# Two fused attention stages on one core: scores in PSUM banks of their own, and a second stage with its pieces in another order

## The chip, the core and the metric

The kernel runs on one core of a Trainium2 chip. The metric is the device time of one launch in microseconds; less is better. TensorE (PE) multiplies, VectorE (DVE), ScalarE (ACT) and GpSimd (POOL) do the elementwise work, and SyncE (SP) issues nearly all transfers of the part that is changed.

## The reference, cut to what matters

`x` and `ctx` are 16 batches of 256 tokens by 256 features. Everything is float32.

```python
# layer 0a: cross attention, 16 heads of width 16
q, k, v = layernorm(x) @ Wq.T + bq, ctx @ Wk.T + bk, ctx @ Wv.T + bv
x = x + softmax(q @ k.T / 4) @ v @ Wo.T + bo
# layer 0b: a block of its own on z = layernorm(x)
h = rmsnorm(z) * ln1;  q, k, v = h @ wqkv.T      # 16 query heads, 4 key heads, rotary embedding
z = z + causal_softmax(q @ k.T / 4) @ v @ wo.T
h = rmsnorm(z) * ln2;  top-2 of 8 experts by softmax(h @ gate.T), each silu(h @ w1.T) * (h @ w3.T) @ w2
out = x + (z + weighted sum of the experts)
```

## The kernel before, in words

The program has six parts one after the other: `project_and_attend` (**stage 1**, the cross attention up to the attended values), `attend_again` (**stage 2**: the output projection of stage 1, the layer norm, the causal attention, the residual `r`, the normed `h2` and the router's logits), then `route`, `dispatch`, `experts` and `combine`, which the change does not touch.

Stages 1 and 2 are software pipelines written out by hand. The outer loop is `for u in ...`: call one turn of it a **pass**. Inside are eight **steps** `p = 0..7`. One pass works on several batches at once: it computes the scores of batch u+2 (two heads in each step), the weights of batch u (two heads in each step), and it scatters the single pieces of work of other batches, called **items** here, over the steps. Every engine has its own list of what it does in which step, and executes it strictly in that order; semaphores tie the lists together. Stage 1 has batches 0..15 and passes -4..16; the first two passes that have scores (-2 and -1) have no weights yet, and the last ones have no projections or scores any more.

What PE does with a head: `score` multiplies q by k (two matmuls into one PSUM bank), VectorE's `maximum` reduces that bank to the row maxima; the maxima are transposed (`turn`), negated and copied by four small transfers (`relay`) into two more rows of `qs`. `weight` multiplies the other way round with those rows, into another bank, and ScalarE's `exponential` reads it; in stage 2 GpSimd's `select` then applies the causal mask. `weigh` multiplies four heads with v; `sums` transposes the result and `normalise` (VectorE) divides.

The q and k of a batch go to heads' places by **relayout**: twelve transfers of 128 or 64 KB, issued by SP one after the other. PE waits for all twelve of batch u+2 at the start of step 0 of pass u (`qk_in`), before that pass's first score.

PSUM has eight banks. Before the change both stages split them so: a **ring** `ps1` of 4, used in turn by scores *and* all items, `ps2` of 3 for weights, 1 for `weigh`. `number()` gives every score and item its number n in the order in which PE makes them; n takes bank n % 4, and PE waits (`free`) until number n-4 has been read and released. So a score waits for the reader of an item four numbers earlier, and everything behind it on PE waits too.

```python
def free(eng, n):
    if n >= RING:
        eng.wait_ge(ring_used[n % RING], n // RING)
```

The items of stage 2, by PE: `a` transposes the attended values of stage 1, `o` projects them (VectorE `add_x` reads it, then `measure` takes the moments), `z` transposes the layer norm, `p0` and `p1` project q, k, v of its two token tiles (ScalarE `values`, VectorE `rope`, GpSimd `rope_sum` follow), `q` and `k` transpose the rotated q and k (ScalarE `high` and VectorE `low` split them into two parts), `a2` and `o2` do for this attention what `a` and `o` did for the first, `h` transposes h2 and `l` multiplies by the gate. GpSimd's `scale` makes z itself in two instructions (L795).

SP's list in a pass u of stage 2 is, in this order: `load(u+7)`, `relayout(u+3)`, `relay(u+1)`, `store(u-2)`. `load(n)` has only two input buffers, so it waits until PE has transposed `a` of batch n-2:

```python
def load(n):
    k = n % LOADED
    if n >= LOADED:
        ready(sp, item_at["a", n - LOADED])
    sp.dma_start(a[k][:], ...).then_inc(a_in[k], 16)
    if n >= LOADED:
        sp.wait_ge(biased, n - LOADED + 1)
```

Of the kernel before, what the change touches and what calls it, by code (L numbers as in the profile page):

```python
# [10 lines left out]
ALU = mybir.AluOpType  # L11
# [3 lines left out]
P = 128  # L15
# [71 lines left out]
def project_and_attend(nc, dram, const):  # L87
# [4 lines left out]
    RING = 4  # L92
    EXPS = 3
# [8 lines left out]

    score_at, turn_at, sums_at, proj_at = {}, {}, {}, {}

    def number():
        n = 0
        for u in range(-4, B + 1):
            for p in range(HP):
                if p == 1 and 0 <= u + 1 < B:
                    turn_at[u + 1], n = n, n + 1  # L110
                if 0 <= u + 2 < B:
                    score_at[u + 2, 2 * p], score_at[u + 2, 2 * p + 1], n = n, n + 1, n + 2
# [9 lines left out]
    with ExitStack() as ctx:  # L122
# [29 lines left out]
        o = [sb(f"o{r}", [P, TC, NH, HD]) for r in range(2)]  # L152
        ps1 = [banks.take([P, 2 * S]) for r in range(RING)]
# [8 lines left out]
        qk_in = some("qk_in", SLOTS)  # L162
        ring_ready, ring_used = some("ring_ready", RING), some("ring_used", RING)
# [24 lines left out]
        with nc.Block() as block:  # L188
# [243 lines left out]
            def _(pe):  # L432
                def score(u, h, first):
# [5 lines left out]
                    out = ps1[n % RING]  # L439
# [3 lines left out]
                    return nc.tensor.matmul(out[:, S:2 * S], qa[:, P:S], ka, start=True, stop=True).then_inc(ring_ready[n % RING], 1)  # L443
# [14 lines left out]
                def pair(u, p):  # L458

                    scored, weighed = 0 <= u + 2 < B, 0 <= u < B  # L460
                    if p == 0 and scored:
# [3 lines left out]
                    if scored and weighed:  # L465
# [8 lines left out]
                    elif scored:  # L474
# [8 lines left out]
                def turn(u):  # L483
                    n = turn_at[u]
                    used(pe, score_at[u, NH - 1])
# [92 lines left out]
def attend_again(nc, dram, const):  # L578
# [5 lines left out]
    RING = 4  # L584
    EXPS = 3
# [12 lines left out]
    FIRST, LAST = -5, B + 1  # L598
# [5 lines left out]
    def number():  # L604
        n = 0
        for u in range(FIRST, LAST + 1):
            for p in range(HP):
                if p == 1 and 0 <= u + 1 < B:
                    turn_at[u + 1], n = n, n + 1
                if 0 <= u + 2 < B:  # L610
                    score_at[u + 2, 2 * p], score_at[u + 2, 2 * p + 1], n = n, n + 1, n + 2
                if p == 3 and 0 <= u - 1 < B:
                    sums_at[u - 1, 1], n = n, n + 1
                if p == 7 and 0 <= u < B:
                    sums_at[u, 0], n = n, n + 1
# [1134 lines left out]
```

## Time and profile before

| | us |
|---|---|
| median of 3 runs | 1577.09 (1574.47 to 1578.47) |
| the profiled execution | 1565.81 |
| its span, first to last instruction | 1564.1 |
| stage 1, first projection to last `sums` | about 29 to 389 |
| stage 2, first `a` to its end | about 405 to 900 |
| router, dispatch, experts, combine | about 900 to 1564 |
| mean granted TensorE clock | 0.864 of full speed |
| busy share of the span | PE 72%, DVE 43%, ACT 33%, POOL 29% |

A row of the timeline gives the start, the duration, the engine, the line in the kernel, the operation with output and input, how many instructions were merged, and in brackets the idle time of that engine before it with what ended it. A row of the waits gives total, times and longest. A row of the windows gives for a stretch the busy time of each engine, the granted clock (1.00 is 2.4 GHz, 0.50 is 1.2 GHz), the busy share of the transfer engines and GB/s. A busy PE is not PE at its peak: matmuls are pipelined, and an item's successor starts about 0.08 us before the end that the row gives.

### The profile page before, as it was taken

Reading aid. Unit: us, or ns where it says so; the run is one execution under the profiler, and the core shown is the slowest. Engines: PE = TensorE matmul, PEld = TensorE weight load, DVE = VectorE, ACT = ScalarE, POOL = GpSimd, SP = SyncE. Lnnn points to the kernel's source line nnn. Section 1 sums busy time; section 2 is a strip of 40 time slices with the busy share of each in tenths; the row PEclk is TensorE's granted clock in tenths of the full one; section 3 lists DMA queues with packets and bytes.
Section 4 is the critical chain, followed back from the end, with each engine's and each line's share of the span. In section 5 each row is a group of like instructions: output and inputs, shape, how many; then the busy total and the mean of one; then the engine's idle time right before and its main releaser. Section 6 shows DMA issues by size and latency. Waiting matters only on the chain. (4 is left out here: it accounts for less than half of the span.)

```text
span 1564.1 us, 24271 instructions
## 1 busy us (share of the span) xinstructions
PE 1124.8 (72%) x7380; PEld 745.7 (48%) x7381; DVE 665.1 (43%) x2134; ACT 518.4 (33%) x1115; POOL 457.2 (29%) x734
## 2 busy tenths in 40 slices
PE   2789999997367887787778710029999999999500
PEld 1556666664245555555556500016666666666300
DVE  4467777782344756566666122001111111111233
ACT  1136666666012544444455400002222222222100
POOL 3211111100433657465645304730000000000276
PEclk9779999999565989999999755559999999999855
DMA  9938878770253443353523183421111111111265
GB/s 319 144 74 124 124 124 123 97 97 30 86 87 69 66 95 81 80 97 59 83 54 68 35 318 119 152 83 40 47 47 40 47 47 44 43 47 47 75 197 179
DMA packets 123391, 148.08 MB, mean 95 GB/s; under 512 B 16928, under 2 KB 98720, under 8 KB 123296
## 3 DMA queue, kind: packets, MB, share of 16 engines
q1 hardware_dynamic: 101520, 108.10, 34.6%
q10 hardware_dynamic: 15632, 22.02, 3.9%
q0 software_dynamic: 6144, 16.79, 3.2%
q8 instruction: 48, 0.79, 0.2%
q14 instruction: 47, 0.39, 0.1%
HBM read 57.72 MB, written 44.04 MB: 65 GB/s over the span
## 5 line engine op out<-in xcount | busy, mean ns | idle before, releaser
L1562 PE MATMUL psum<-experts_w,p_xT 128*128 x576 | 261.3, 597 | 0.9 <-ACT p_xT L1515 0.5
L1629 POOL DMA_INDIRECT p_y<-ys,rows x64 | 65.8, 1028 | 457.6 <-PEq L1606 438.4
L285 DVE TENSOR_REDUCE s_mx<-psum 128x2 f32<-128x512 f32 x256 | 165.5, 687 | 78.8 <-PE psum L443 78.8
L1496 DVE TENSOR_TENSOR p_g<-psum,p_sg 128x512 f32<-128x512 f32 x72 | 49.8, 692 | 345.2 <-PE psum L1562 345.2
L865 DVE CUSTOM_DVE_ANT_0 s_masked_scores<-psum,mask 128x256 f32<-128x256 f32 x256 | 107.4, 420 | 146.6 <-PE psum L1102 146.6
L378 ACT ACTIVATE s_w<-psum 128x512 f32<-128x512 f32 x256 | 139.6, 596 | 76.3 <-PE psum L456 76.3
L1562 PEld LDWEIGHTS psum<-experts_w,p_xT 128*128 128x128 f32 x576 | 104.8, 192 | 105.8 <-issue 105.8
L1009 ACT ACTIVATE s_w<-psum 128x384 f32<-128x384 f32 x256 | 112.1, 491 | 118.1 <-PE psum L1115 116.3
L772 POOL TENSOR_SCALAR_AFFINE_SELECT s_w<-s_w 128x256 f32<-128x256 f32 x256 | 100.4, 411 | 145.6 <-ACT s_w L1009 144.6
L1572 PE MATMUL psum<-experts_w,p_gT 128*128 x576 | 136.4, 380 | 0.8 <-ACT p_gT L1509 0.8
L1572 PEld LDWEIGHTS psum<-experts_w,p_gT 128*128 128x128 f32 x576 | 104.1, 191 | 12.5 <-issue 1.5
L1101 PE MATMUL psum<-s_ks,s_qs 48*128 48x256 f32 x256 | 83.1, 391 | 37.3 <-DVE s_qr L929 11.5
L1539 PE MATMUL psum<-ident,p_x 128*128 128x128 f32 x144 | 27.8, 275 | 105.7 <-DMA p_x<-xs 105.7
L442 PE MATMUL psum<-s_ks,s_qs 48*128 48x256 f32 x256 | 82.1, 353 | 30.0 <-DVE s_kl L323 10.0
L1191 PE MATMUL psum<-s_wo,s_aT 128*128 128x256 f32 x256 | 84.4, 488 | 24.5 <-DVE s_ql L936 23.1
L1515 ACT COPY p_xT<-psum 128x256 f32<-128x256 f32 x72 | 26.8, 372 | 203.1 <-PE psum L1539 203.1
L1539 PEld LDWEIGHTS psum<-ident,p_x 128*128 128x128 f32 x144 | 20.3, 142 | 143.9 <-issue 143.9
L1101 PEld LDWEIGHTS psum<-s_ks,s_qs 48*128 48x128 f32 x256 | 49.1, 203 | 78.4 <-issue 30.3
L455 PE MATMUL psum<-s_qs,s_ks 50*128 50x256 f32 x256 | 81.8, 349 | 4.7 <-ACT s_w L378 4.7
L1509 ACT COPY p_gT<-psum 128x512 f32<-128x512 f32 x72 | 42.1, 585 | 129.7 <-PE psum L1548 129.7
L1409 POOL DMA_INDIRECT xs<-p_h,rows x64 | 62.6, 977 | 72.3 <-DMA p_h<-h 53.7
L1114 PE MATMUL psum<-s_qs,s_ks 50*128 50x256 f32 x256 | 79.9, 372 | 2.9 <-ACT s_w L1009 2.9
(187 smaller groups left out, 2345.5 us busy)
## 6 DMA issues: line engine op xcount, KB each, us to landing
s_qs<-s_qh SPq DMA_DIRECT2D x128, 128.0 KB, 4.4
xs<-zero ACTq DMA_DIRECT2D x1, 9216.0 KB, 35.9
p_x<-xs SPq DMA_DIRECT2D x72, 128.0 KB, 2.0
ys<-p_y SPq DMA_DIRECT2D x72, 128.0 KB, 1.7
s_x<-in_x SPq DMA_DIRECT2D x32, 256.0 KB, 3.3
s_qs<-s_ql SPq DMA_DIRECT2D x64, 128.0 KB, 4.6
s_ks<-s_kh SPq DMA_DIRECT2D x64, 128.0 KB, 6.6
experts_w<-in_w ACTq DMA_DIRECT2D x8, 1024.0 KB, 14.0
```

The lines of the kernel that those rows point to most:

```text
L285: nc.vector.tensor_reduce(mx[u % 2][:, :, col(h)], ps1[n % RING][:].rearrange("p (c k) -> p c k", k=S), AX.X, ALU.max).then_inc(ring_used[ ...
L378: nc.scalar.activation(w[h // 4][:, h % 4, :], ps2[n % EXPS][:], ACT.Exp, scale=SCALE).then_inc(exp_done, 1)
L442: return nc.tensor.matmul(out[:, 0:S], qa[:, 0:P], ka, start=True, stop=True)
L455: return nc.tensor.matmul(out[:, 0:S], ka[:, 0:P], qa, start=True, stop=True)
L772: nc.gpsimd.affine_select(out=view, in_=view, compare_op=ALU.is_ge, fill=0.0, base=0, pattern=[[0, 2], [1, P]], channel_multiplier=-1).the ...
L865: nc.vector.tensor_tensor_reduce(masked_scores[n % RING][:, 0:S], ps1[n % RING][:, 0:S], const["mask2"][:], 1.0, -3.0e38, ALU.add, ALU.max ...
L1009: nc.scalar.activation(w[h // 4][:, h % 4, :], ps2[n % EXPS][:, 0:W2], ACT.Exp, scale=SCALE).then_inc(exp_done, 1)
L1101: return nc.tensor.matmul(out[:, 0:S], qa[:, P:S], ka, start=True, stop=True)
L1114: return nc.tensor.matmul(out[:, 0:S], ka[:, 0:P], qa, start=True, stop=True)
L1191: mm = nc.tensor.matmul(ps1[m % RING][:, t * D:(t + 1) * D], src[:, cc, t * P:(t + 1) * P], tile[:, cc, :], start=(cc == 0), stop=(cc == D ...
L1562: mm = nc.tensor.matmul(out[:], xT[s][:, c, :], w13[:, e, c, half * FF:(half + 1) * FF], start=(c == 0), stop=(c == DC - 1))
L1572: mm = nc.tensor.matmul(py[s][:], gT[s][:, f, :], w2[:, e, f, :], start=(f == 0), stop=(f == FC - 1))
```

## The change

In **both stages** scores leave the ring. They get banks `ps0` (`SCORES`: 3 in stage 1, 2 in stage 2), numbers and two counting semaphores of their own; a score waits only for the maximum of the score 3 (or 2) before it. The ring keeps the items: 2 banks in stage 1, 3 in stage 2. The weights' banks fall from 3 to 2 in both. Stage 1's order of work stays as it was on every engine.

In **stage 2** the order of the items changes on PE, VectorE, ScalarE and GpSimd, the passes run from -6 to 18 in place of -5 to 17, z is made by ScalarE (`centre`, two activations with scale and bias) instead of GpSimd, for which GpSimd computes two more small columns, and SP's list in a pass becomes `relay(u+1)`, `load(u+8)`, `relayout(u+3)`, `store(u-2)`.

```diff
 # stage 1 (stage 2 likewise with SCORES = 2, RING = 3, EXPS = 2)
-    RING = 4
-    EXPS = 3
+    SCORES = 3
+    RING = 2
+    EXPS = 2
...
                 def maximum(u, h):
                     n = score_at[u, h]
-                    ready(dve, n)
-                    nc.vector.tensor_reduce(mx[u % 2][:, :, col(h)], ps1[n % RING][:].rearrange("p (c k) -> p c k", k=S),
-                                            AX.X, ALU.max).then_inc(ring_used[n % RING], 1)
+                    dve.wait_ge(scored, n + 1)
+                    nc.vector.tensor_reduce(mx[u % 2][:, :, col(h)], ps0[n % SCORES][:].rearrange("p (c k) -> p c k", k=S),
+                                            AX.X, ALU.max).then_inc(score_used, 1)
...
                     if first:
-                        free(pe, n)
+                        if n >= SCORES:
+                            pe.wait_ge(score_used, n - SCORES + 1)
...
 # stage 2: numbers of the ring, (step, item, batch)
+                for at, table, key, b in ((0, item_at, "o", u + 5), (1, turn_at, None, u + 1), (1, item_at, "z", u + 4),
+                                          (2, item_at, "o2", u - 2), (3, sums_at, 1, u - 1), (3, item_at, "q", u + 3),
+                                          (3, item_at, "k", u + 3), (4, item_at, "p0", u + 4), (5, item_at, "l", u - 3),
+                                          (5, item_at, "a2", u - 1), (6, item_at, "p1", u + 4), (6, item_at, "a", u + 6),
+                                          (7, sums_at, 0, u), (7, item_at, "h", u - 2)):
...
 # stage 2, SP
-                    if LOADED <= u + 7 < B:
-                        load(u + 7)
+                    if 0 <= u + 1 < B:
+                        relay(u + 1)
+                    if LOADED <= u + 8 < B:
+                        load(u + 8)
                     if 0 <= u + 3 < B:
                         relayout(u + 3)
-                    if 0 <= u + 1 < B:
-                        relay(u + 1)
...
 # stage 2, GpSimd scale(n)
-                    for t in range(TC):
-                        ins = nc.gpsimd.tensor_scalar(z[n % KEPT][:, t, :], x1[n % KEPT][:, t, :], mv[:, t, 0:1], sc[k][:, 1, t:t + 1],
-                                                      ALU.subtract, ALU.mult)
-                    ins.then_inc(z_out, 1)
+                    nc.gpsimd.tensor_tensor(sc[k][:, 6, :], mean, const["neg_one"][:, 0:TC], ALU.mult).then_inc(scaled, 1)
+                    pool.wait_ge(scaled, 8 * n + 3)
+                    nc.gpsimd.tensor_tensor(sc[k][:, 7, :], sc[k][:, 6, :], sc[k][:, 1, :], ALU.mult).then_inc(scaled, 1)
...
 # stage 2, VectorE, now ahead of the step's two maxima: normalise(u - 1, 0) in step 0, add_x in 1, add_z in 3,
 # rope(u + 4, 1) in 7; behind them: measure in 2, normalise(u - 1, 1) in 3, low in 4, logits and rope(u + 4, 0) in 5, norm in 6
+                        if p == 4 and 0 <= u + 3 < B:
                             low("q", u + 3)
                             low("k", u + 3)
...
 # stage 2, ScalarE, in step 6
+                def centre(n):
+                    k = n % 2
+                    act.wait_ge(scaled, 8 * n + 4)
+                    if n >= KEPT:
+                        used(act, item_at["o2", n - KEPT])
+                    for t in range(TC):
+                        ins = nc.scalar.activation(z[n % KEPT][:, t, :], x1[n % KEPT][:, t, :], ACT.Identity, bias=sc[k][:, 7, t:t + 1],
+                                                   scale=sc[k][:, 1, t:t + 1])
+                    ins.then_inc(z_out, 1)
...
 # stage 2, PE
-                        if p == 1 and 0 <= u + 5 < B:
-                            pe.wait_ge(a_in[(u + 5) % LOADED], 16 * ((u + 5) // LOADED + 1))
-                            turn_in("a", a[(u + 5) % LOADED], u + 5)
+                        if p == 6 and 0 <= u + 6 < B:
+                            pe.wait_ge(a_in[(u + 6) % LOADED], 16 * ((u + 6) // LOADED + 1))
+                            turn_in("a", a[(u + 6) % LOADED], u + 6)
```

Two places show the new order. The first is SP in a middle pass of stage 2, before (s_a<-q1o and s_x<-in_x are `load`, the twelve from s_qh, s_ql, s_kh and s_kl are `relayout`, s_nmh and s_nml are `relay`, r and h are `store`):

```order
L707 DMA s_a<-q1o 128x2x256 [waits s2_ring_ready0]
L710 DMA s_x<-in_x 128x2x256 [waits s2_biased]
L725 DMA s_qs<-s_qh 16x4x512 [waits s2_ring_used1,s2_head_ready]
L725 DMA s_qs<-s_qh 16x4x512
L725 DMA s_qs<-s_ql 16x4x512 x2
L725 DMA s_qs<-s_qh 16x4x512 x2
```

and in the changed kernel:

```order
L742 DMA s_qs<-s_nmh 1x8x256 [waits s2_ring_used2]
L742 DMA s_qs<-s_nml 1x8x256
L742 DMA s_qs<-s_nmh 1x8x256
L742 DMA s_qs<-s_nml 1x8x256
L715 DMA s_a<-q1o 128x2x256 [waits s2_ring_ready0]
L718 DMA s_x<-in_x 128x2x256 [waits s2_biased]
L733 DMA s_qs<-s_qh 16x4x512 [waits s2_ring_used0,s2_head_ready]
L733 DMA s_qs<-s_qh 16x4x512
L733 DMA s_qs<-s_ql 16x4x512 x2
L733 DMA s_qs<-s_qh 16x4x512 x2
```

The relay is now ahead of the load; the load still stands ahead of the relayout, and the `a` that it waits for is another one (the next places). The second place is PE between two steps of a middle pass of stage 2. Before, the transpose of `a` (s_a) stands in step 1, behind a `weigh` (s_w), ahead of that of the rotated q and k:

```order
L1163 MATMUL psum<-s_w,s_v 32x256 x4
L1163 MATMUL psum<-s_w,s_v 32x128 x4
L1183 MATMUL psum<-ident,s_a 128x128 x4
L1210 MATMUL psum<-ident,s_qk 128x128 x4
L1215 MATMUL psum<-ident,s_qk 64x128 x2
```

and in the changed kernel it stands at the end of step 6, behind `p1`, ahead of the first score and weight of step 7:

```order
L1219 MATMUL psum<-s_wqkv,s_zT 128x384 x2
L1203 MATMUL psum<-ident,s_a 128x128 x4
L1121 MATMUL psum<-s_ks,s_qs 128x256
L1134 MATMUL psum<-s_qs,s_ks 128x256
L1122 MATMUL psum<-s_ks,s_qs 128x128
L1135 MATMUL psum<-s_qs,s_ks 128x128
```

So `a` moved from the second step to the seventh. Behind it there come only the second head of step 7, one `weigh`, one `sums` and `h`, and then the next pass begins.

## Rows read from the trace of the kernel before

**Rows 1.** Windows: a pass of stage 1 with scores and no weights, middle of stage 1.

```profile
60.00:84.00 24.00, 17.50 (x68) 12.38 (x67) 13.70 (x26) 3.11 (x7) 3.33 (x4) 0.71 0.88 120
...
200.00:219.00 19.00, 17.93 (x169) 11.99 (x168) 14.55 (x31) 11.92 (x25) 3.33 (x4) 1.00 0.82 123
```

**Rows 2.** Windows: start and middle of stage 2.

```profile
444.00:470.00 26.00, 17.89 (x68) 11.44 (x69) 14.27 (x78) 2.64 (x6) 7.35 (x12) 0.63 0.35 67
...
655.00:682.00 27.00, 21.27 (x186) 14.93 (x186) 16.85 (x86) 12.25 (x30) 16.26 (x31) 0.94 0.39 85
```

**Rows 3.** Timeline of PE in stage 1, one middle pass: scores that waited.

```profile
207.98 0.38 PE L442 MATMUL psum<-s_ks,s_qs 48*128 48x256 f32 x1 [0.33 <-DVE s_ql L323]
...
213.25 0.38 PE L442 MATMUL psum<-s_ks,s_qs 48*128 48x256 f32 x1 [0.49 <-DVE s_kl L323]
...
218.18 0.35 PE L442 MATMUL psum<-s_ks,s_qs 48*128 48x256 f32 x1 [0.24 <-DVE s_v L335]
```

**Rows 4.** Timeline of PE in stage 1, first passes with and without scores.

```profile
47.39 1.89 PE L529 MATMUL psum<-s_cT,s_wk 128*128 128x256 f32 x8
...
63.58 0.41 PE L442 MATMUL psum<-s_ks,s_qs 48*128 48x256 f32 x1 [2.05 <-DVE s_ql L323]
...
64.14 3.50 PE L529 MATMUL psum<-s_cT,s_wk 128*128 128x256 f32 x8
```

**Rows 5.** Timeline of stage 1: high k on ScalarE; PE after a transfer, a weight that waited.

```profile
210.69 0.84 ACT L407 ACTIVATE s_kh<-psum,s_bk 128x256 fp32r<-128x256 f32 x2 [1.05 <-PE psum L529]
...
347.72 0.35 PE L442 MATMUL psum<-s_ks,s_qs 48*128 48x256 f32 x1 [1.68 <-DMA s_ks<-s_kl]
...
363.55 0.39 PE L455 MATMUL psum<-s_qs,s_ks 50*128 50x256 f32 x1 [0.64 <-ACT s_w L378]
```

**Rows 6.** Waits of PE from 520 to 800 us: first and last of nine rows.

```profile
PE psum L1191 <- DVE s_ql L936: 17.5, 10, 1.8
...
PE psum L1210 <- DVE s_z L945: 1.2, 1, 1.2
```

**Rows 7.** Timeline of PE: first scores of passes -2, 0, 8 and 13 of stage 2.

```profile
444.36 0.58 PE L1101 MATMUL psum<-s_ks,s_qs 48*128 48x256 f32 x2 [6.03 <-DMA s_ks<-s_kl]
...
494.09 0.33 PE L1101 MATMUL psum<-s_ks,s_qs 48*128 48x256 f32 x1
...
706.55 0.39 PE L1101 MATMUL psum<-s_ks,s_qs 48*128 48x256 f32 x1
...
833.08 0.35 PE L1101 MATMUL psum<-s_ks,s_qs 48*128 48x256 f32 x1 [0.44 <-issue]
```

**Rows 8.** Timeline of SP in stage 2: first and last issue of a relayout, a load, a later relayout.

```profile
433.12 1.29 SPq L725 DMA_DIRECT2D s_qs<-s_qh  x2
...
439.56 1.23 SPq L725 DMA_DIRECT2D s_ks<-s_kl  x2
447.79 0.38 SPq L707 DMA_DIRECT2D s_a<-q1o  x1
...
504.52 1.29 SPq L725 DMA_DIRECT2D s_qs<-s_qh  x2
```

**Rows 9.** Timeline of PE in stage 2, a middle pass: one of each item at full clock.

```profile
603.33 0.63 PE L1183 MATMUL psum<-ident,s_a 128*128 128x128 f32 x4 [1.28 <-DVE s_z L945]
603.79 0.60 PE L1210 MATMUL psum<-ident,s_qk 128*128 128x128 f32 x4
604.23 0.38 PE L1215 MATMUL psum<-ident,s_qk 128*64 128x128 f32 x2
...
606.97 1.97 PE L1191 MATMUL psum<-s_wo,s_aT 128*128 128x256 f32 x8 [1.75 <-DVE s_ql L936]
...
609.47 0.86 PE L1163 MATMUL psum<-s_w,s_v 128*32 128x256 f32 x16
...
611.81 1.56 PE L1199 MATMUL psum<-s_wqkv,s_zT 128*128 128x384 f32 x4
...
622.54 1.03 PE L1223 MATMUL psum<-s_gate,s_hT 128*128 128x8 f32 x8 [0.82 <-DVE s_qr L929]
```

More of the change, by code:

```diff
@@ L152, in project_and_attend @@
         o = [sb(f"o{r}", [P, TC, NH, HD]) for r in range(2)]
+        ps0 = [banks.take([P, 2 * S]) for r in range(SCORES)]
         ps1 = [banks.take([P, 2 * S]) for r in range(RING)]
@@ L162, in project_and_attend @@
         qk_in = some("qk_in", SLOTS)
+        scored, score_used = one("scored"), one("score_used")
         ring_ready, ring_used = some("ring_ready", RING), some("ring_used", RING)
@@ L642, in attend_again @@
         st, mv = sb("st", [P, TC, 6]), sb("mv", [P, TC, 2])
-        sc = [sb(f"sc{s}", [P, 6, TC]) for s in range(2)]
+        sc = [sb(f"sc{s}", [P, 8, TC]) for s in range(2)]
         qc, qr = ([sb(f"{n}{t}", [P, GROUPS, KW]) for t in range(TC)] for n in ("qc", "qr"))
@@ L653, in attend_again @@
         nml = [sb(f"nml{r}", [NH, S], F32R) for r in range(2)]
-        masked_scores = [sb(f"masked_scores{r}", [P, S + P]) for r in range(RING)]
+        masked_scores = [sb(f"masked_scores{r}", [P, S + P]) for r in range(SCORES)]
         w = [sb(f"w{g}", [P, 4, W2]) for g in range(QUADS)]
@@ L662, in attend_again @@
         h2 = [sb(f"h2{r}", [P, TC, D]) for r in range(2)]
+        ps0 = [banks.take([P, 2 * S]) for r in range(SCORES)]
         ps1 = [banks.take([P, 2 * S]) for r in range(RING)]
@@ L673, in attend_again @@
         qk_in = some("qk_in", SLOTS)
+        scored, score_used = one("scored"), one("score_used")
         ring_ready, ring_used = some("ring_ready", RING), some("ring_used", RING)
@@ L974, in _ @@
                     for p in range(HP):
+                        if p == 0 and 0 <= u - 1 < B:
+                            normalise(u - 1, 0)
+                        if p == 1 and 0 <= u + 5 < B:
+                            add_x(u + 5)
+                        if p == 3 and 0 <= u - 2 < B:
+                            add_z(u - 2)
+                        if p == 7 and 0 <= u + 4 < B:
+                            rope(u + 4, 1)
                         if 0 <= u + 2 < B:
@@ L1097, in score @@
                     ka = ks[k][r0:r0 + 3 * HD, h // GROUP, :]
-                    out = ps1[n % RING]
+                    out = ps0[n % SCORES]
                     if first:
-                        free(pe, n)
+                        if n >= SCORES:
+                            pe.wait_ge(score_used, n - SCORES + 1)
                         return nc.tensor.matmul(out[:, 0:S], qa[:, P:S], ka, start=True, stop=True)
-                    return nc.tensor.matmul(out[:, S:S + P], qa[:, 0:P], ka[:, 0:P], start=True, stop=True).then_inc(ring_ready[n % RING], 1)
+                    return nc.tensor.matmul(out[:, S:S + P], qa[:, 0:P], ka[:, 0:P], start=True, stop=True).then_inc(scored, 1)
                 def weight(u, i, first):
@@ L1675, in _ @@
                 n = 0
-                for name, value in (("neg_half", -0.5), ("eps", EPS), ("inv_d", 1.0 / D), ("ident", 0.0), ("ones", 1.0), ("before", 1.0),
+                for name, value in (("neg_half", -0.5), ("neg_one", -1.0), ("eps", EPS), ("inv_d", 1.0 / D), ("ident", 0.0), ("ones", 1.0), ("before", 1.0),
                                     ("mask2", 0.0), ("zero", 0.0)):
```

175 lines of the change are left out of this document (81 added, 94 removed).

## The prediction

> **What bounds the kernel now.** The page's busy times (the table above) name TensorE, with 72% of the span, but as an average over parts with other limits. The windows separate them. In the middle of stage 1 PE is busy 17.9 of 19 us at the full clock, so at most a twentieth can be won there; VectorE is busy 14.6 and ScalarE 11.9 [rows 1]. In the middle of stage 2 PE is busy 21.3 of 27 us and VectorE 16.9 [rows 2]: nobody is full, so the order and its waits set the pace. At the start of stage 2 PE has the clock at 0.63. The change reaches nothing behind stage 2.
>
> The timeline shows what those waits are. In stage 1 three scores in each pass wait for VectorE's reader of an item (low q, low k, v) that holds their bank of the ring: 0.33 + 0.49 + 0.24 = 1.06 us [rows 3]. In the two passes that have scores and no weights yet the same waits are about 2 us each, and behind them the next projection runs at half clock: 3.50 us for eight matmuls that take 1.89 at full clock [rows 4]. In stage 2 the waits of PE from 520 to 800 us are nine rows, the longest and the shortest of which are shown [rows 6]; together they are 59 us in 10 passes. All are for VectorE's reader of a ring entry.
>
> **Passes of stage 2.** Measured at the first score of a pass [rows 7], passes -2 and -1 take (494.09 - 444.36) = 49.7 us together, passes 0 to 7 (706.55 - 494.09) = 212.5, passes 8 to 12 (833.08 - 706.55) = 126.5.
>
> **Stage 1, the waits that go.** With banks of their own, a score waits for the maximum three scores earlier. VectorE has finished that one at every step of the middle pass that I followed, by 0.1 us or more. The items' ring of 2 asks that the item two before is released; the tightest place is k, which now waits for low q, and it is released as PE gets there. So the three waits go. Each also cost the overlap of a matmul with the one before, 0.11 us: 1.06 + 0.33 = 1.39 us in each of 12 passes, 16.7 us. In passes -2 and -1, three waits of 2 us and most of three half-clock projections (1.6 us each) go, at most 10.8 us per pass; VectorE's own 13.7 us of work [rows 1] and the remaining half clock leave about 7: 14 us for two.
>
> **Stage 1, the wait that comes.** Weights have two banks: a weight now waits for the exponential two heads earlier. Beside projections the exponentials are done by then, except in step 6, where `high k` (0.84 us [rows 5]) holds ScalarE back: 0.3 us in 12 passes, 3.6 us. In the last four passes no projection lies between two steps. With three banks a weight already waited 0.64 us in every second step there [rows 5]; with two, the second weight of a step waits for the first exponential of that step's predecessor and the next: I take 0.4 us for each of 16 pairs of steps, 6 us, between 2 (if the `weigh` between steps covers half) and 12. Stage 1 together: -16.7 - 14 + 3.6 + 6 = -21 us, between -30 and -10.
>
> **Stage 2, PE without waits.** Followed from the first score of a pass, with the durations of [rows 9] and 0.61 us for two heads' scores and weights: seven pairs of heads 4.3; o and o2 1.97 each; two p 1.56 each; three `weigh` 0.86 each; q and k 0.98; l 1.03; sums, z, a2 and a 0.63 each; turned maxima 0.38 like k. That is 18.9, less 15 overlaps of 0.08, plus 0.35 where p1 must wait for rope of p0: 18.0 us to the end of the transpose of `a`. Then the last pair, one weigh, sums and h: a pass would be 20.7 us, against 26.6 before. VectorE (17 us) keeps up, because its readers of the ring now stand ahead of the maxima. The ring of 3 asks for the item three before, which has been read everywhere but at p1. Two score banks are enough as VectorE is less than a step behind. z by ScalarE: two activations, 0.84 us by the like of [rows 5], in its step 6, where it is idle; GpSimd loses two large instructions and gains two tiny ones. ScalarE's cover is the 1.6 us of p1 on PE; without it, 0.8 us would be added. Both lie off the path: nothing.
>
> **Stage 2, the wait that comes.** SP issues in order. In pass u it must get through load(u+8) before relayout(u+3), and load(u+8) waits for `a` of batch u+6, which PE now transposes in step 6, 18.0 us into the pass. Before, it waited for step 1. The relayout cannot be early, then: SP sees `a` at once and needs about 1.1 us for the two loads (0.38 for the first [rows 8], as much for the second, and the gaps), and from the first issue of the relayout to PE's first score it was 444.36 - 433.12 = 11.2 us when PE waited for nothing else [rows 7, 8]: 6.4 us to the start of the last two issues and 4.8 behind it. Before, a relayout started at 504.5, over 12 us ahead of its reader, and hid. Now 18.0 + 1.1 + 11.2 = **30.3 us is the least that a pass can take**, where PE has 20.7 us of work. PE stands still for almost 10 us in every pass.
>
> [...]
>
> **The clock behind the pause.** After the 6 us pause of [rows 7] PE's clock stood at 0.63 on average over the next 26 us [rows 2], and one projection at half clock costs 3.50 - 1.89 = 1.6 us more [rows 4]. Between 0 (the clock comes back at once) and 5 us (o, z, the weigh and o2 all at half clock) I take 2.6 per pass, one and a half projections. A full pass is then 32.9 us.
>
> Early passes lack items: pass 0 has no o2, l, a2, h of earlier batches and is held by VectorE's 17 us instead: 29.5; pass 1 30.4; pass 2 31.9; passes 3 to 7 32.9 each. Sum 256.3 against 212.5: **+43.8 us**. Passes -2 and -1: 28.8 each, 57.6 against 49.7: +7.9. From pass 8 on no load stands in the way (u+8 is 16), and the relayout starts when VectorE's low q is done, by the same count in the new order 12.5 us into the pass: 12.5 + 11.2 = 23.7, and 1.6 for the clock: 25.3 for three passes, 23.3 and 21.3 for the two with fewer items, 120.5 against 126.5: -6.0. Start of the stage: the same chain up to the first relayout, +1. Last passes: two weight banks cost a little, fewer ring waits give some back, +1. Stage 2: +43.8 + 7.9 - 6.0 + 2 = +48 us.
>
> **Sum.** -21 + 48 = +27 us. The profiled execution took 1565.8 us, so 1593 by its own time; the median of the runs shown is 1577.1, 11 us above the profiled one, and on that base the prediction is 1577 + 27 = **1604 us**, 1.7% slower.
>
> **The rivals.** *The clock holds.* If TensorE is back at 2.4 GHz right after each pause, 26 us fall away in the ten long passes and 8 in the five others: 27 - 34 = -7, 1570 us. For it: in stage 1 a 1.68 us pause was followed by matmuls at full clock [rows 5]. Against it: every longer pause shown here was followed by half clock. 0.13. *The relayout isn't held*, and the kernel is faster: the mechanism is the same list of SP, its place load(u+8), L715. It decides if `a` is transposed before low q is done, 12.5 us into the pass; then passes 0 to 7 take 24.5 us like later ones: 196 against 212.5, and passes -2 and -1 48 against 49.7. Stage 2 gives -16.5 - 1.7 - 6 + 2 = -22, the whole -43: 1534 us. For it: all the ring waits do go. Against it: `a` is written in step 6, and PE and SP both keep their order. 0.06. *The pause costs more*: half clock over most of each pass, 5 us for 2.6, as in the first passes of stage 2 [rows 2, 7], and stage 1's last passes at their bound: 27 + 24 + 6 = +57, 1634 us. 0.13. *The change does nothing in stage 1* (VectorE becomes the bound as soon as scores run free): -6 instead of -21, 1619 us. 0.08.
>
> **How the numbers follow.** The forecast has 0.60. The range takes the bounds of the clock (26 us down to 10, up to 20) and of stage 1 (9 down, 11 up) together, and reaches over most of the first and third rivals: 1566 to 1635 us. A measurement of this kernel can tell 0.3%, about 5 us, from no change. Faster by more than that: the second rival, over half of the first, and a little of the forecast's lower tail, 0.18. Within it: 0.07. Slower: 0.75.
>
> **What would show it.** Right: PE's waits for s_ks (relayout) at the first score of passes -2 to 7 of 8 to 12 us each, and about 3 us in passes 8 to 12; SP's wait at L715 for the transpose of `a` is the longest of SP's in stage 2; passes 3 to 7 32 to 34 us apart; hardly any wait of PE for low q, low k or v in stage 1, whose two first score passes shrink from 24 to 17 us; 0.5 in the clock behind each pause; waits of weights for exponentials in the last passes of stage 1. Wrong: passes of stage 2 of 30 us with the clock at 1.00, or under 25 us with no wait for s_ks, or stage 1 no shorter than before.

## Result and profile after

| | us |
|---|---|
| before, beside these runs, median of 12 | 1575.53 (1569.16 to 1586.23) |
| changed, median of 12 | 1591.49 (1580.69 to 1599.19) |
| ratio, 95% interval | 1.0092 (1.0062 to 1.0122) |
| the profiled execution, span | 1592.14, 1590.4 |
| mean granted TensorE clock | 0.833 (before 0.864) |

The kernel is 0.9% slower; 1604 was forecast. The medians differ by 16 us and the two profiled executions by 26, because the profiled execution of before is shorter than any of its twelve runs. What follows compares profiles with profiles, stage by stage. The first `a` of stage 2 is transposed at 381.57 us (before 404.78), the last logits of stage 2 start at 928.98 (before 903.10): **stage 1 is 23.2 us shorter and stage 2 49.1 us longer** (forecast 21 and 48). The same stage differs between executions too: the old stage 2 takes 498.3 us here, from the first `a` to the last logits, and 506.9 in the profile of `e3_stage1_alone` below, which has the same code there. So some 9 us of the 49.1 lie in a short execution of before, and the ratios of the runs weigh more than a difference of two profiles.

The windows of the changed kernel: first score passes and the middle of stage 1, first pass of stage 2, one of its later passes. They answer to [rows 1, 2].

```profile
60.00:84.00 24.00, 19.12 (x117) 13.53 (x116) 21.82 (x44) 6.54 (x15) 6.68 (x8) 1.00 1.09 159
182.00:200.00 18.00, 18.00 (x176) 12.42 (x174) 14.86 (x32) 12.34 (x27) 3.50 (x5) 1.00 0.83 143
420.00:451.00 31.00, 18.31 (x62) 11.38 (x62) 13.91 (x77) 3.63 (x8) 5.49 (x11) 0.56 0.30 56
...
728.46:755.08 26.62, 22.94 (x193) 16.62 (x194) 17.87 (x86) 13.58 (x33) 13.87 (x31) 0.88 0.36 64
```

In stage 1 VectorE has 21.8 us of work in the first 24 (13.7 before) at the full clock, and in the middle PE is busy the whole time: the waits for low q, low k and v [rows 3, 4] are gone. In stage 2 PE does less in each microsecond than before. The waits of PE say why, first in stage 2 (from 400 us on), then in stage 1; columns are total, times, longest:

```profile
PE psum L1121 <- DMA s_ks<-s_kl: 124.6, 16, 11.7
PE psum L1121 <- DVE s_mx L874: 6.9, 16, 0.8
PE psum L1219 <- DVE s_qr L935: 3.2, 9, 0.7
...
PE psum L460 <- ACT s_w L382: 7.4, 14, 0.7
...
PE psum L447 <- DVE s_mx L289: 2.9, 3, 1.1
```

The nine rows of 59 us in 10 passes [rows 6] have given way to one large one: the first score of each pass waits for the relayout. PE's first scores of passes 0, 7, 8 and 9 (L1121), then PE and SP at the end of pass 4:

```profile
481.03 0.58 PE L1121 MATMUL psum<-s_ks,s_qs 48*128 48x256 f32 x1 [11.69 <-DMA s_ks<-s_kl]
...
696.24 0.58 PE L1121 MATMUL psum<-s_ks,s_qs 48*128 48x256 f32 x1 [8.26 <-DMA s_ks<-s_kl]
...
728.46 0.58 PE L1121 MATMUL psum<-s_ks,s_qs 48*128 48x256 f32 x1 [9.78 <-DMA s_ks<-s_kl]
...
755.08 0.38 PE L1121 MATMUL psum<-s_ks,s_qs 48*128 48x256 f32 x1 [3.36 <-DMA s_ks<-s_kl]
```

```profile
622.83 0.60 PE L1203 MATMUL psum<-ident,s_a 128*128 128x128 f32 x4
...
623.46 0.36 SPq L715 DMA_DIRECT2D s_a<-q1o  x1
623.87 0.47 SPq L718 DMA_DIRECT2D s_x<-in_x  x1
624.44 1.29 SPq L733 DMA_DIRECT2D s_qs<-s_qh  x2
...
631.58 1.23 SPq L733 DMA_DIRECT2D s_ks<-s_kl  x2
...
634.92 0.58 PE L1121 MATMUL psum<-s_ks,s_qs 48*128 48x256 f32 x1 [9.07 <-DMA s_ks<-s_kl]
...
635.96 3.70 PE L1211 MATMUL psum<-s_wo,s_aT 128*128 128x256 f32 x8
```

The transpose of `a` ends at 623.43; 0.03 us later the load goes out, 1.0 us after that the relayout, 10.5 us after that the first score runs, and the projection behind it takes 3.70 us where it takes 1.99 at full clock. This is the chain of the prediction. SP's wait at L715 is 125.9 us in 12 times, the longest 23.0. SP waits as long in total for the negated maxima at L742 (130.7 us in 16 times, the longest 10.5), but those waits end before `a` is transposed (the last relay of this pass went out at 611.94 us), so they hold nothing up here.

The last two batches of stage 1 have weights alone; call them its **tail**. They answer to the third of [rows 5]:

```profile
325.63 1.07 PE L460 MATMUL psum<-s_qs,s_ks 50*128 50x256 f32 x2 [0.64 <-ACT s_w L382]
...
326.85 1.93 PE L506 MATMUL psum<-s_w,s_v 128*32 128x256 f32 x16
...
331.24 1.06 PE L460 MATMUL psum<-s_qs,s_ks 50*128 50x256 f32 x2 [0.69 <-ACT s_w L382]
```

```profile
336.00:350.00 14.00, 12.63 (x76) 6.37 (x76) 0.68 (x2) 6.24 (x12) 0.00 (x0) 0.50 0.00 1
```

The same work before lies behind the last turn of maxima at 360.09 us:

```profile
360.09:374.09 14.00, 11.56 (x128) 6.46 (x126) 2.16 (x6) 11.76 (x23) 0.00 (x0) 1.00 0.07 23
```

PE waits 0.6 to 0.7 us for an exponential at every second pair, and is at half clock (0.50), at which its 12.6 busy us hold less work (76 records) than 11.6 did before (128). From the last turn of maxima to the first `a` of stage 2 it is 59.9 us (44.7 before). The waits and the half clock do not always go together: in the profile of `e2_three_inputs`, which has the same stage 1, PE waits as long in the tail (4.9 us in 8 times for 5.1 in 8), the clock stays near full, and it is 48.6 us:

```profile
337.32:351.32 14.00, 10.92 (x104) 5.97 (x103) 1.36 (x4) 9.55 (x18) 0.00 (x0) 0.97 0.06 19
```

In the seven profiles with this stage 1 the tail takes 48.6 to 59.9 us, and the first `a` comes at 371.9 to 383.1.

### The profile page after: what moved, and what is told of

The parts are those of the page before. It is cut to its first block and busy times, and to the rows that moved or that the text cites. A ratio compares the mean times of both kernels' runs of the same rounds, so it can differ in the third digit from the quotient of the medians.

```text
span 1590.4 us, 24312 instructions
## 1 busy us (share of the span) xinstructions
PE 1136.3 (71%) x7380; PEld 755.3 (47%) x7381; DVE 666.3 (42%) x2134; ACT 530.0 (33%) x1147; POOL 421.5 (27%) x735
## 5 line engine op out<-in xcount | busy, mean ns | idle before, releaser
L1121 PE MATMUL psum<-s_ks,s_qs 48*128 48x256 f32 x256 | 91.2, 415 | 132.2 <-DMA s_ks<-s_kl 124.6
L1121 PEld LDWEIGHTS psum<-s_ks,s_qs 48*128 48x128 f32 x256 | 52.8, 216 | 170.2 <-DMA s_ks<-s_kl 128.4
L1592 PEld LDWEIGHTS psum<-experts_w,p_gT 128*128 128x128 f32 x576 | 103.9, 190 | 12.6 <-issue 1.5
L1211 PE MATMUL psum<-s_wo,s_aT 128*128 128x256 f32 x256 | 97.0, 544 | 6.3 <-ACT s_aT L1037 6.3
L1134 PE MATMUL psum<-s_qs,s_ks 50*128 50x256 f32 x256 | 89.0, 403 | 3.2 <-ACT s_w L1016 3.2
L460 PE MATMUL psum<-s_qs,s_ks 50*128 50x256 f32 x256 | 84.1, 365 | 7.6 <-ACT s_w L382 7.4
## 6 DMA issues: line engine op xcount, KB each, us to landing
experts_w<-in_w ACTq DMA_DIRECT2D x8, 1024.0 KB, 13.9
```

What stands on the lines that cost most here:

```text
L460: return nc.tensor.matmul(out[:, 0:S], ka[:, 0:P], qa, start=True, stop=True)
L1121: return nc.tensor.matmul(out[:, 0:S], qa[:, P:S], ka, start=True, stop=True)
L1134: return nc.tensor.matmul(out[:, 0:S], ka[:, 0:P], qa, start=True, stop=True)
L1211: mm = nc.tensor.matmul(ps1[m % RING][:, t * D:(t + 1) * D], src[:, cc, t * P:(t + 1) * P], tile[:, cc, :], start=(cc == 0), stop=(cc == D ...
L1592: mm = nc.tensor.matmul(py[s][:], gT[s][:, f, :], w2[:, e, f, :], start=(f == 0), stop=(f == FC - 1))
```

## Experiments

Each ratio is to the kernel before, with its 95% interval; "stage 2" is from the first transpose of `a` to the last logits in the profile (before 498.3 us, changed 547.4). "By the ratios" means the difference of two ratios times 1575 us.

### The two stages apart

`e3_stage1_alone` is stage 1 of the changed kernel with stage 2 of the kernel before; `e4_stage2_alone` the other way round.

```diff
+ project_and_attend of the changed kernel, attend_again of before    (e3)
+ project_and_attend of before, attend_again of the changed kernel    (e4)
```

> Stage 1 of the changed kernel with stage 2 of the kernel before. Theory (the parts add): 23 us less than before (range 18 to 28), the first a of stage 2 is transposed at about 382 us, and passes 0 to 7 of stage 2 take 212 us as before. Rival (what stage 1 wins is lost in stage 2 since it begins with a slower clock or with its loads less far ahead): 10 us or less.

> Stage 1 of the kernel before with stage 2 of the changed kernel. Theory (the parts add): about 49 us more than before in a profile of each, passes 0 to 7 at 247 us. Rival (the pauses cost less when stage 1 is the old one): 35 us or less.

Measured: 1550.8 us, 0.9848 (0.9809 to 0.9887), and 1617.7 us, 1.0283 (1.0242 to 1.0324). That is -24 and +44.5 us; their sum, +20.5, agrees within the intervals with the whole change (+14.5 by its ratio). The first `a` comes at 382.74 us in the one; passes 0 to 7 take 250.9 us in the other (forecast 247). The parts add within those intervals, and the change is one gain and one larger loss.

### Why the relayout waits

`e1_load_behind` only swaps two entries of SP's list; `e2_three_inputs` leaves the list and gives `a` and `x` a third buffer, so that the load waits for the transpose of a batch earlier.

```diff
-                    if LOADED <= u + 8 < B:
-                        load(u + 8)
                     if 0 <= u + 3 < B:
                         relayout(u + 3)
+                    if LOADED <= u + 8 < B:
+                        load(u + 8)
```
```diff
-    LOADED = 2
+    LOADED = 3
...
                 load(1)
+                load(2)
```

> The changed kernel with one thing moved: in stage 2 SP issues the load of batch u+8 behind the relayout of batch u+3, not ahead of it. Theory (SP's order: the relayout stands behind a load that waits for the late transpose of a): the relayout starts when VectorE's low q is done, the pause at the first score falls from 9-12 us to the 3-4 us that passes 8 to 12 of the changed kernel show, and passes 0 to 7 (247 us in the changed kernel) come down to about 26 us each, the length of its passes 8 to 12: 208. Passes -2 and -1 fall from 61 to about 50. Together about 50 us less than the changed kernel, and some 24 us less than before. Rival 1 (PE's or VectorE's own work in the new order is the limit and the wait for s_ks only takes up slack): passes 0 to 7 stay over 29 us, less than 10 us gained. Rival 2 (the transfers themselves are late whenever they start, because the loads collide with them): the pause stays over 8 us.

> The changed kernel with three input buffers for a and x in stage 2 for two, SP's order left as it is. The load of batch u+8 then waits for the transpose of a of batch u+5, which is a whole pass earlier. Theory (the late transpose of a holds the load and so the relayout behind it): as for the load behind the relayout, about 50 us less than the changed kernel; the two agree within 5 us, since the two loads ahead cost SP 1.1 us only and the relayout waits for low q anyway. Rival (two loads ahead of the relayout cost by their issue or by their traffic, whatever they wait for): less than half of that gain.

Measured: 1528.4 us, 0.9717 (0.9676 to 0.9758), and 1528.5 us, 0.9706 (0.9668 to 0.9745). By the ratios both gain 59 to 61 us on the changed kernel, ten more than expected, and they agree. Passes 0 to 7 take 204.8 us in the first (247.4 changed; 208 expected), passes -2 and -1 47.7 (61.2), stage 2 488.4. One pass of it, SP and PE:

```profile
601.65 1.93 SPq L733 DMA_DIRECT2D s_qs<-s_qh  x2
...
610.02 0.58 SPq L715 DMA_DIRECT2D s_a<-q1o  x1
...
613.53 0.58 PE L1121 MATMUL psum<-s_ks,s_qs 48*128 48x256 f32 x1 [3.89 <-DMA s_ks<-s_kl]
```

The cause of the long pause is shown, by two edits that have nothing in common but the wait they remove. A pause of 3.9 us stays, because the relayout still cannot start before `low q` (in step 4), and from its first issue to the score it takes 11.9 us here.

### The clock behind the pause

`e6_filled_pause` has PE run matmuls on constants ahead of the wait for the relayout, in passes -1 to 7; nothing reads them. `e10_short_fill` has 20 for 32.

```diff
                     if p == 0 and maxed:
+                        if -1 <= u < 8:
+                            n = score_at[u + 2, 0]
+                            if n >= SCORES:
+                                pe.wait_ge(score_used, n - SCORES + 1)
+                            for _ in range(FILL):
+                                nc.tensor.matmul(ps0[n % SCORES][:, 0:S], const["ident"][:], wo[:, 0, :], start=True, stop=True)
                         pe.wait_ge(qk_in[(u + 2) % SLOTS], QK_DMAS * ((u + 2) // SLOTS + 1))
```

> The changed kernel with 32 matmuls on constants added in stage 2, written to the bank of the next score ahead of PE's wait for the relayout, in passes -1 to 7; nothing reads them, and they fill some 7.6 us of a pause of 8 to 12 us. Theory (the clock falls behind each pause and costs the path from the first score to the transpose of a about 2 us): the clock behind the pause is 1.00, a is transposed 18.0 us into the pass for 20.0, passes 3 to 7 fall from 31.7 to 30.3 us, and the kernel is 7 to 15 us shorter than the changed one though it does more. Rival 1 (VectorE sets when a is transposed): no change in the time though the clock is 1.00. Rival 2 (the clock falls for another reason than the idle time, and more work on PE makes it worse): slower than the changed kernel.

Measured: 1614.2 us, 1.0231 (1.0192 to 1.0269), slower than the changed kernel, as rival 2 has it, but not for its reason. One filler, and the window of its pass:

```profile
603.17 13.98 PE L1147 MATMUL psum<-s_wo,ident 128*128 128x256 f32 x64
```

```profile
586.00:620.00 34.00, 33.69 (x258) 26.59 (x260) 17.79 (x87) 13.51 (x34) 13.83 (x31) 1.00 0.34 68
```

I had priced a filler by a row of eight records for 1.99 us, taking each record for one matmul of 128 by 256; each is half of one (64 records for 32 matmuls). The fillers took 14 us, more than the pause, and were the bound themselves. The clock did stay at 1.00, so the run gave the length for the next:

> The changed kernel with 20 filler matmuls in place of 32 ahead of the wait for the relayout. In the trace with 32 each took 0.437 us, 13.98 us in all, so they were longer than the pause and set the pass themselves; 20 take 8.7 us and end ahead of the relayout. In that trace a was transposed 17.8 us into the pass at full clock, for 20 to 21 in the changed kernel. Theory (the clock costs 2 us per pass on the path to the transpose of a): passes 3 to 7 at 30.1 to 30.4 us for 31.7, the clock at 1.00 behind the pause, the kernel 5 to 15 us under the changed one. Rival 1 (the fillers' own end or their bank holds the first score): no gain. Rival 2 (the relayout gets slower when PE is busy): the time from its first issue to the first score is over 11.5 us.

Measured: 1572.4 us, 0.9983 (0.9949 to 1.0016): 17 us less than the changed kernel, with more work in it. Pass 5, PE, SP and its window:

```profile
638.54 0.60 PE L1210 MATMUL psum<-ident,s_a 128*128 128x128 f32 x4
...
640.16 1.29 SPq L734 DMA_DIRECT2D s_qs<-s_qh  x2
...
651.44 0.38 PE L1122 MATMUL psum<-s_ks,s_qs 48*128 48x256 f32 x1 [1.25 <-DMA s_ks<-s_kl]
```

```profile
621.32:651.44 30.12, 28.56 (x233) 22.02 (x234) 17.77 (x86) 13.49 (x33) 13.79 (x31) 1.00 0.40 78
```

`a` ends 17.8 us into the pass (18.0 by the count in the prediction), the relayout goes out 1.0 us later and the score runs after another 11.3. Passes 3 to 7 average 30.1 us (29.6 to 31.5; the longest has the clock at 0.95 and not 1.00) for 31.7 (30.6 to 32.6): with the clock held a pass is 1.6 us shorter, and 1.9 over passes 0 to 7. On the path to `a` it is 2.0 us, of which the relayouts, 0.4 us longer on average in this run, take some back. It is the price of standing still, paid on top.

### Banks without the new order

`e7_banks_alone` keeps the old order in stage 2 (and the old stage 1) and has the banks alone:

```diff
-    RING = 4
-    EXPS = 3
+    SCORES = 2
+    RING = 3
+    EXPS = 2
...
-                score_at[u + 2, 2 * p], score_at[u + 2, 2 * p + 1], n = n, n + 1, n + 2
+                score_at[u + 2, 2 * p], score_at[u + 2, 2 * p + 1], s = s, s + 1, s + 2
...
-                out = ps1[n % RING]
+                out = ps0[n % SCORES]
```

> Stage 1 of the kernel before, and in stage 2 the banks alone: two for scores, three for items, two for weights, with the old order of pieces and z still made by GpSimd. Theory (the waits for ring entries in stage 2 come from readers that stand late in VectorE's order, so that banks alone help little; three of the nine waits are scores that wait for an item's reader and go): 5 to 20 us less than before. Rival 1 (the shared ring was the whole cause): 40 us less or more. Rival 2 (with three banks for eleven items of a pass the items wait more than they did in a ring of four with the scores): slower than before.

Measured: 1506.2 us, 0.9549 (0.9517 to 0.9581), 71 us less than before. My theory fell and rival 1 holds. Its window over one pass, and its two largest waits of PE from 520 to 800 us:

```profile
613.60:635.27 21.67, 20.19 (x193) 14.52 (x192) 17.03 (x86) 12.86 (x31) 15.76 (x31) 1.00 0.59 106
```

```profile
PE psum L1214 <- DVE s_z L948: 5.5, 9, 0.6
PE psum L1187 <- DVE s_h L957: 5.4, 12, 0.6
```

PE is busy 20.2 of 21.7 us. The eight rows of its waits sum to 28.8 us in those 280 us, against 59 in [rows 6], and passes of 21.7 to 22.5 us stand against a mean of 27.0 before. About 1 us of the difference is the clock: PE was busy 21.3 us at 0.94 in a window of before [rows 2] and is busy 20.2 at 1.00 here. By the profiles stage 2 is 62 us shorter and not 71, for the short execution of before. What I had read as "readers that stand late in VectorE's order" was VectorE itself being late: in a shared ring each reader of an item also held up the scores, VectorE then ran out of scores to reduce, and so reached the next reader later still. The traces fit this: VectorE's wait for scores falls from 95.8 us to 64.7 in those 280 us, though more passes lie in them. That the one wait feeds the other is argued from them and not shown by an edit of its own.

### The rest of the new order's cost

`e11_qk_early` is the changed kernel with the load behind the relayout and, in addition, the transposes of q and k and ScalarE's high parts in step 1 and the low parts in step 2, as before. All else of the new order stays.

```diff
-  (3, item_at, "q", u + 3), (3, item_at, "k", u + 3)
+  (1, item_at, "q", u + 3), (1, item_at, "k", u + 3)
...
-                        if p == 4 and 0 <= u + 3 < B:
+                        if p == 2 and 0 <= u + 3 < B:
                             low("q", u + 3)
                             low("k", u + 3)
```

> The new order of stage 2 with the load behind the relayout (1528 us by itself), and with the transposes of q and k back in step 1 with their high part, and the low parts in step 2, as in the kernel before. Theory (what is left of the pause, 3.4 us in each pass and the half clock behind it, is there because low q stands in step 4, so that the relayout starts 13.9 us into the pass): the relayout starts some 7 us into the pass, the wait for s_ks goes, and a pass takes 21.7 to 22.5 us as with the banks alone in the old order; about 16 passes by 3.5 us, 1472 us (1465 to 1490). Rival (the new order has another limit, rope or its items' ring, that the pause covers): passes of 24 us or more, 1505 us or more.

Measured: 1464.6 us, 0.9278 (0.9232 to 0.9323). Its window from one turn of maxima to the next, and the relayout in it:

```profile
591.25:612.12 20.87, 20.25 (x193) 14.68 (x192) 17.46 (x86) 13.60 (x33) 13.80 (x32) 1.00 0.60 110
```

```profile
596.57 1.28 SPq L733 DMA_DIRECT2D s_qs<-s_qh  x2
```

The relayout starts 5.3 us behind the turn of maxima, where it was 9.8 in the run with the load behind and 17.5 in the changed kernel. Passes take 20.9 us, with PE busy 20.25: the 20.7 that the prediction counted for PE without waits. Stage 2 takes 421.4 us, 15 less than with the banks alone. So the new order, with z on ScalarE, is the better one but for two places in it, and these two cost 547.4 - 421.4 = 126 us: 59 for the load ahead of the relayout, and 67 more for q and k in step 3 once the load is out of the way.

### Banks in stage 1

`e5_three_weight_banks` gives stage 1 of the changed kernel 2, 2 and 3 banks for 3, 2 and 2; `e8_both_fixed` adds the load behind the relayout.

```diff
-    SCORES = 3
+    SCORES = 2
     RING = 2
-    EXPS = 2
+    EXPS = 3
```

> The changed kernel with stage 1's banks given as scores 2, items 2, weights 3, in place of 3, 2, 2; stage 2 as in the changed kernel. Theory (two banks for the weights make PE wait 0.6 to 0.7 us at each second pair of the last two passes, which have weights alone, and it then runs them at half clock): the last passes of stage 1 keep the full clock, the time from the last turn of maxima to the first transpose of stage 2 falls from 60 us towards the 45 of before, and the kernel is about 12 us shorter than the changed one (between 6 and 16). Rival 1 (PE drops to half clock there whatever the banks are, because VectorE and DMAs have finished and the rest is bound by ScalarE): less than 4 us. Rival 2: two score banks bring back waits for maxima in the middle of stage 1, which takes 5 us or more of the gain: passes longer than 17.8 us.

> The changed kernel with both edits, the load behind the relayout in stage 2 (1528 us by itself) and three banks for the weights in stage 1. Theory (they act in different stages and add): 1528 less the gain of three weight banks, so about 1516 us, 3.6% less than before. Rival (the faster end of stage 1 is lost in the start of stage 2, which waits for its own loads): 1526 us or more.

Measured: 1598.1 us, 1.0138 (1.0108 to 1.0168), and 1540.8 us, 0.9784 (0.9760 to 0.9808): 7 us more than the changed kernel, 11 more than the run with the load behind. The tail did what the theory said (full clock, from the last turn of maxima to the first of stage 2 117.0 us for 133.6, so -16.5), but the last turn itself came at 344.07 us for 321.69. Of these 22.4 us, 6.2 lie ahead of the first turn (a time that differs by up to 4 us between executions), 11 in the next two passes (22.7 and 20.0 us long for 14.9 and 16.7), 3 in eleven passes of 18.1 for 17.8, 2 in the last turns. Rival 2 was right in kind, the waits for maxima come back, but the larger part of the loss lies in the first passes, where VectorE is the bound (21.8 of 24 us above), and not in the middle: the third score bank is worth more than the third weight bank.

`e9_best` has both at their time: the changed stage 1, whose weights of the last two batches also go round the three score banks, which are idle by then; stage 2 with the banks alone.

```diff
+        LATE = NH * (B - 2)
+        late_banks = ps2 + ps0
+
+        def weight_bank(n):
+            return late_banks[(n - LATE) % len(late_banks)] if n >= LATE else ps2[n % EXPS]
```

> Stage 1 of the changed kernel, in which the weights of its last two batches also use the three score banks (no scores are left by then, so five banks serve them in turn), and stage 2 of the kernel before with the banks alone (1506 us with the old stage 1). Theory (stage 1 gives 22 us as alone, its tail another 15 that the half clock and the waits for exponentials cost, and stages add): 1506 - 22 - 15 = 1469 us; the last turn of maxima to the first turn of stage 2 in under 105 us. Rival (the tail is bound by ScalarE whatever the banks are): 1484 us, and PE still at half clock there.

Measured: 1459.1 us, 0.9261 (0.9213 to 0.9309). Two windows of the tail:

```profile
322.00:336.00 14.00, 12.99 (x159) 7.72 (x159) 4.01 (x10) 11.83 (x25) 0.00 (x0) 1.00 0.07 23
336.00:350.00 14.00, 8.46 (x100) 4.84 (x99) 2.04 (x6) 8.30 (x17) 0.00 (x0) 0.99 0.12 39
```

PE keeps the full clock, and the first `a` comes at 364.18 us, 18.6 us sooner than in the run with the changed stage 1 and the old stage 2. The tail takes 39.4 us: 16 less than there (55.8), 9 less than in the one profile of the changed stage 1 whose clock stayed near full (48.6).

### Who makes z

`e12_z_gpsimd` is the run with q and k early, with the five banks in the tail of stage 1 and z made by GpSimd again.

```diff
-                    nc.gpsimd.tensor_tensor(sc[k][:, 6, :], mean, const["neg_one"][:, 0:TC], ALU.mult).then_inc(scaled, 1)
...
+                    for t in range(TC):
+                        ins = nc.gpsimd.tensor_scalar(z[n % KEPT][:, t, :], x1[n % KEPT][:, t, :], mv[:, t, 0:1], sc[k][:, 1, t:t + 1],
+                                                      ALU.subtract, ALU.mult)
+                    ins.then_inc(z_out, 1)
...
-                        if p == 6 and 0 <= u + 5 < B:
-                            centre(u + 5)
```

> The run with q and k early (1464.6 us) with two edits in different stages: the five banks for the last weights of stage 1, as in the best run so far, and z made by GpSimd again in stage 2 as in the kernel before. The stages are read apart by the turns of maxima. Theory: the tail gives the 20 us that it gave with the old order of stage 2 (last turn to first turn of stage 2 from 117 to about 96 us), and z costs nothing on either engine, since GpSimd makes it a pass before PE reads it: passes stay at 20.9 us, 1445 us in all. Rival (z's move to ScalarE is a part of what makes the short passes possible, since GpSimd is busy 13 of 21 us and two large instructions more make its other work late): passes of 21.5 us or more, 1455 us or more.

Measured: 1453.4 us, 0.9226 (0.9186 to 0.9267), the shortest of all, but by the tail alone (the first `a` 16.4 us sooner). Stage 2 took 428.5 us for 421.4, and the middle passes 21.9 us for 20.9. The rival holds:

```profile
520.00:541.50 21.50, 20.20 (x192) 14.50 (x191) 16.80 (x87) 12.51 (x31) 15.87 (x31) 1.00 0.55 103
```

```profile
DVE s_h L972 <- POOL s_sc L843: 9.6, 8, 1.3
```

With GpSimd busy 15.9 us of a pass for 13.8, VectorE waits 1.2 us in each for its factors, which is not among the waits over 3 us of the run with q and k early. The same kernel with z on ScalarE should come to about 1448 us, an estimate (1464.6 - 16.4); it was not run.

## The prediction, point by point

- **Stage 1, waits that go** (-16.7, with +3.6 for `high k`: -13.1). The ten passes from the third turn on are 1.55 us shorter each, 17.0 us with one at the end. The waits went. The 1.55 us are more than the 1.39 I counted for them, so the cost at `high k` was over-estimated and the waits a little under-estimated. The rival "the change does nothing in stage 1" is out, by the -24 us of stage 1 alone.
- **Stage 1, first passes** (-14). Measured -23.5 up to the third turn of maxima: 10.2 ahead of the first, then 14.9 for 23.9 and 16.7 for 21.0. The mechanism is right, the term too small: I left room for a half clock that did not come back, the window shows 1.00 for 0.71 [rows 1]. The time ahead of the first turn differs by up to 4 us between executions of the same stage.
- **Stage 1, the last passes** (+6, bounds 2 to 12). Measured +17.2 (2.0 in the last two turns, 15.2 behind them). The waits' share was right: in the profile whose clock stayed near full in the tail, `e2_three_inputs`, the same sum is 6.0 us (2.1 and 3.9). PE's waits for exponentials rise from 4.7 us in 9 to 7.4 in 14 for all of stage 1. The step that failed is that the term had waits alone: in most executions PE also fell to half clock there, where `weigh` takes 1.93 us for 1.07, and that adds up to 11 us. This error and the one before nearly cancel; that stage 1 came out at -23 for -21 is luck.
- **Stage 2, PE without waits** (`a` at 18.0, a pass of 20.7). Right, and shown twice: `a` at 17.8 with the clock held, passes of 20.9 with q and k early, where hardly any wait is left.
- **Stage 2, SP's order** (the least pass 30.3 us). The wait is right: it is shown by the two edits that remove it. As a least length 30.3 is slightly high: passes at full clock took 29.6 to 30.1, because a relayout took 9.7 to 11.3 us to the first score in passes 3 to 7 of the changed kernel, and not always 11.2. The rival "the relayout isn't held" is out.
- **The clock** (2.6 us per pass). Measured 1.6 in passes 3 to 7, 1.9 over passes 0 to 7. With it passes 0 to 7 took 247.4 us for 256.3, +34.9 for +43.8. "The clock holds" and "the pause costs more" are both out.
- **Passes 8 to 12** (-6.0). Measured +2.6 (129.1 us for the 120.5 of the sum). Of the 8.6 us between, 2.2 lie in the three full passes (26.6, 25.2 and 26.2 us for 25.3 each), where the relayout went out 13.9 to 15.3 us in (743.74 after 728.46 in pass 8), for the 12.5 plus 1.6 of clock that I had. The step that failed is the length of the last two, 26.5 and 24.6 us for 23.3 and 21.3: I had them shorter for having fewer items, but their relayouts went out 15.1 and 13.2 us in and the first score followed 11.3 to 11.4 us later, as in the full ones. A pass that waits for its relayout gets shorter only if the relayout starts earlier.
- **Passes -2 and -1** (+7.9). Measured +11.5 (61.2 us): the waits that end them are 10.8 and 11.7 us.
- **Start, end, z** (+1, +1, nothing). Measured -1.3 and +1.4. z is nothing in the changed kernel as far as its trace shows, but not in a kernel without the pause. The parts of stage 2 sum to +49.1 for +48, which is luck as well: 9 us too much in passes 0 to 7 against 12 too little in passes 8 to 12 and in -2 and -1.
- **The base.** +26 between profiles for +27 forecast, but +14.5 us by the ratio of the runs. The pass lengths of before were read from one short execution and set on the median: the same stage 2 took 506.9 us beside the changed stage 1, for the 498.3 that I compared with. That is 9 of the 12 us between +27 and +14.5, and so most of the distance from 1604 to 1591.5. For a base, the terms and the median should come from like executions.
- **What the prediction did not ask** is which part of the change does what in stage 2. It counted the freed ring waits only as part of the new order and never priced the banks with the old one. They alone give 62 us there by the profiles, and the rest of the change takes these back and 49 more (71 and 44.5 by the runs).

For a transfer that GpSimd issues, the Trainium skill (DMA: Bandwidth & Descriptors, section Anatomy of one DMA — SWDGE (gpsimd) path) gives 2.0 us fixed and the bytes over 436 GB/s, an estimate of 2.3 us for 128 KB. Those compared here are issued by SP. The changed kernel's list of them has (count, KB each, median us from issue to landing)

```profile
s_qs<-s_qh SPq DMA_DIRECT2D x128, 128.0 KB, 4.6
...
p_x<-xs SPq DMA_DIRECT2D x72, 128.0 KB, 2.0
```

The second, loads of the expert stage from DRAM, lies near that estimate; the relayout, twelve transfers issued back to back from SBUF to SBUF, takes twice as long.

## What to carry to other kernels

Where an engine issues transfers in program order, write down for each what it waits for and what stands behind it: one load whose buffer is released late held up twelve transfers that were ready, and cost 59 us, 56 of them in ten passes. Move a piece only after asking which transfer its result starts, and how many microseconds that transfer needs until its reader. And test the parts of a change apart, for here 0.9% slower was a change of banks worth 4.5% in stage 2 and 1.5% in stage 1, hidden under two misplaced pieces of a new order.

## What was not expected of the hardware

- Work that nobody reads made the kernel faster: 20 matmuls in a pause of some 9 us, in nine passes, held the granted clock at 0.95 to 1.00 in passes 0 to 6 (0.73 to 0.84 without) and gained 17 us by the ratios.
- In the tail of stage 1 waits of 0.6 to 0.7 us at every second pair, 5 us in 8 times, went with a granted clock that fell to 0.50 to 0.60 in six profiles and stayed at 0.91 to 0.97 in a seventh. With five banks the waits were 0.2 us and the clock kept 0.99 to 1.00. That the short waits bring the clock down is not shown.
- Transfers of the same size from the same queue land after 2.0 us in one stage and 4.6 in another. They differ in source (DRAM and SBUF) and in how many are under way; no run separates the two.
